# First attention: outputs moved from the eviction tile straight to the output product's operand, and normalised there

## The edit

Outputs no longer go through DRAM. Each head's 16 output rows go by DMA from the eviction tile straight into the SBUF tile that the output product reads; only the sums of the first 14 heads go to DRAM, and come back once, are inverted by VectorE and loaded as broadcast inverses into the buffer that held the modulation weights, and the outputs are scaled there, all in the scores stage. For the last two heads the values have 16 columns of ones, so that the sums come out of the product already broadcast over 16 rows; VectorE inverts the tile, and the inverses go by DMA from SBUF to SBUF. The last head's product is cut into two halves of the tokens, in two PSUM banks, of which the first is taken out before the product's end. The bias of the values becomes part of the gated output bias (by a small product in the projection stage), which GpSimd adds to the residual during the scores. The output stage is left with the last head's late scaling, the product by Wo, and one VectorE instruction that gates it and adds the residual.

```diff
@@ attn0_project
+                out.load(sp)
...
+                nc.vector.tensor_tensor(out.gbo[:], PS[:, MOD, 2 * MOD_COLS:2 * MOD_COLS + DC], out.bo[:], ALU.add).then_inc(mod_done, 1)
+                dve.wait_ge(mod_done, 5)
+                nc.vector.tensor_tensor(out.gbo[:], out.gbo[:], mod[:, 0, GA], ALU.mult).then_inc(mod_done, 1)
...
+                out.bias(PS[:, MOD, 2 * MOD_COLS:2 * MOD_COLS + DC])
@@ attn0_scores
+        def put(queue, buf, src, base, h, g, part, done):
+            dst, cols = blocks_of(buf, h, g, part)
+            rows = slice(32 * g + base, 32 * g + base + HD0)
+            queue.dma_start(dst, src[rows, cols].rearrange("f (i c) -> f i c", c=P)).then_inc(done, 16)
...
             def _(sp):
+                    if h == STORED - 1:
+                        for b in range(2):
+                            sp.wait_ge(o_out[b], N_OUT * STORED // 2)
+                        sp.dma_start(sums_of[:], pieces(core.sum_dram)).then_inc(sums_in, 16)
+                sp.wait_ge(inverted, 1)
+                sp.dma_start(pieces(core.recip_dram), sums_of[:]).then_inc(inverse_out, 16)
+                sp.wait_ge(inverse_out, 16)
+                for c, heads in enumerate((range(0, HPC), range(HPC, STORED))):
+                    n = S - WIN0
+                    src = core.recip_dram[heads.start:heads.stop, WIN0:S].unsqueeze(1).broadcast_to([len(heads), HD0, n])
+                    sp.dma_start(inverse[c][0:len(heads) * HD0, WIN0 - O_FIRST:], src).then_inc(inverse_in, 16)
+                sp.wait_ge(r_sb, 1)
+                for g in range(4):
+                    put_inverses(sp, STORED, g, range(0, 4), r14_out)
+                sp.wait_ge(r_sb, 2)
+                for g in range(4):
+                    put_inverses(sp, NH0 - 1, g, FIRST_HALF, early_inverses)
+                sp.wait_ge(r_sb, 3)
+                for g in range(3):
+                    put_inverses(sp, NH0 - 1, g, LAST_HALF, late_inverses)
...
             def _(pool):
                 def store(h):
                     pool.wait_ge(o_sb, h + 1)
+                    if h < STORED:
+                        dst = core.sum_dram[h].rearrange("(i g c) -> g i c", g=4, c=P)
+                        src = O[h % 2][HD0::32, :].rearrange("g (i c) -> g i c", c=P)
+                        pool.dma_start(dst, src).then_inc(o_out[h % 2], 16)
                     for g in range(4):
-                        i0 = first_block(g, 0)
-                        dst = core.o_dram[h].rearrange("f (i g c) -> g f i c", g=4, c=P)[g]
-                        src = O[h % 2][32 * g:32 * g + HD0 + 1, :].rearrange("f (i c) -> f i c", c=P)
-                        pool.dma_start(dst[:, i0:], src[:, i0:]).then_inc(o_out[h % 2], 16)
+                        put_values(pool, h, g, range(0, 4), o_out[h % 2])
...
+                    if h == RING:
+                        for c in range(DC):
+                            window = core.X[:, c, WIN0:S]
+                            nc.gpsimd.tensor_scalar(window, window, out.gbo[:, c:c + 1], None, ALU.add).then_inc(biased, 1)
+                pool.wait_ge(early_sb, 1)
+                for g in range(4):
+                    put_values(pool, NH0 - 1, g, FIRST_HALF, early_values)
+                pool.wait_ge(o_sb, NH0)
+                for g in range(2, 4):
+                    put_values(pool, NH0 - 1, g, LAST_HALF, late_pool)
...
             def _(dve):
+                dve.wait_ge(sums_in, 16)
+                nc.vector.reciprocal(sums_of[:], sums_of[:]).then_inc(inverted, 1)
+                dve.wait_ge(o_sb, STORED + 1)
+                nc.vector.reciprocal(R[0][:], O[STORED % 2][:]).then_inc(r_sb, 1)
+                dve.wait_ge(inverse_in, 16 * 2)
+                for c, rows in enumerate((slice(0, P), slice(0, (STORED - HPC) * HD0))):
+                    o = out.o[rows, c, WIN0 - O_FIRST:]
+                    nc.vector.tensor_tensor(o, o, inverse[c][rows, WIN0 - O_FIRST:], ALU.mult).then_inc(scaled, 1)
+                dve.wait_ge(pv_done, PAIRS * (NH0 - 1) + PAIRS // 2)
+                dve.wait_ge(o_out[1], N_OUT * STORED // 2)
+                at = half_of(FIRST_HALF)
+                nc.vector.tensor_copy(O[1][:, at], PS[:, OB, at]).then_inc(early_sb, 1)
+                nc.vector.reciprocal(R[1][:, at], PS[:, OB, at]).then_inc(r_sb, 1)
+                dve.wait_ge(o_sb, NH0)
+                at = half_of(LAST_HALF)
+                nc.vector.reciprocal(R[1][:, at], O[1][:, at]).then_inc(r_sb, 1)
...
+                nc.vector.tensor_tensor(o, o, inverse[1][rows, DONE_EARLY.start - O_FIRST:DONE_EARLY.stop - O_FIRST],
+                                        ALU.mult).then_inc(scaled, 1)
...
             def _(act):
-                    nc.scalar.copy(O[h % 2][:], PS[:, OB]).then_inc(o_sb, 1)
+                    last = h == NH0 - 1
+                    at = half_of(LAST_HALF if last else range(0, 4))
+                    nc.scalar.copy(O[h % 2][:, at], PS[:, LATE_B if last else OB, at]).then_inc(o_sb, 1)
...
+                act.wait_ge(o_sb, NH0)
+                for g in range(2):
+                    put_values(act, NH0 - 1, g, LAST_HALF, late_values)
+                act.wait_ge(r_sb, 3)
+                put_inverses(act, NH0 - 1, 3, LAST_HALF, late_inverses)
...
                 def values(h, kt):
+                    v = VU[h % RING][:, kt] if h < STORED else VL[h - STORED][:, kt]
+                    n_out = HD0 + 1 if h < STORED else BROAD
+                    parts = ((OB, FIRST_HALF), (LATE_B, LAST_HALF)) if h == NH0 - 1 else ((OB, range(0, 4)),)
-                    for g in range(4):
+                    for (bank, part), g in itertools.product(parts, range(4)):
...
+                        mm = nc.tensor.matmul(PS[32 * g:32 * g + n_out, bank, i0 * P:part.stop * P], v,
+                                              probs[:, g, i0:part.stop], start=(kt == 0), stop=(kt >= ends),
@@ attn0_out (new body)
+        def _(dve):
+            nc.vector.tensor_tensor(o, o, inverse, ALU.mult).then_inc(late, 1)
+            for u in range(WINDOW.n):
+                dve.wait_ge(o_ps, u + 1)
+                for c in range(DC):
+                    x = X[:, c, WINDOW.at(u)]
+                    nc.vector.scalar_tensor_tensor(x, PS[:, 2 * (u % 2) + c, 0:T], core.mod[:, 0, GA, c:c + 1], x,
+                                                   ALU.mult, ALU.add).then_inc(x_done, 1)
+        def _(pe):
+            for u in range(WINDOW.n):
+                if u == first_late:
+                    pe.wait_ge(late, 1)
+                wait(pe, x_done, DC * (u - 1))
+                for c in range(DC):
+                    for k in range(DC):
+                        mm = nc.tensor.matmul(PS[:, 2 * (u % 2) + c, 0:T], wo[:, k, c * P:(c + 1) * P], out.at(k, WINDOW.at(u)),
+                                              start=(k == 0), stop=(k == DC - 1))
+                mm.then_inc(o_ps, 1)
```

More of the change, by code:

```diff
@@ L573 @@
 QBLK0 = WIN0 // P
+O_FIRST = QBLK0 * P
 T0 = ALL.w
@@ L641, in constants, with __init__, load, at @@
         queue.dma_start(self.QS[p][at + PAD_ROW:at + STK, :].bitcast(F32).rearrange("o (a c) -> o a c", a=2), ones).then_inc(done, 16)
-def attn0_project(core, H, VV, W, wm_in_sbuf, wm_in, pad_row, one_rows, stacks):
+class Attn0Out:
+    def __init__(self, core, st):
+        sb = lambda n, sh: st.enter_context(core.nc.sbuf_tensor("a0o_" + n, sh, F32))
+        self.core = core
+        self.o = sb("o", [P, DC, S - O_FIRST])
+        self.wo, self.bv, self.bo, self.gbo = sb("wo", [P, DC, D]), sb("bv", [P, DC]), sb("bo", [P, DC]), sb("gbo", [P, DC])
+        self.w_in = core.sem("a0o_w_in")
+    def load(self, sp):
+        io = self.core.io
+        sp.dma_start(self.wo[:], io["woT"].rearrange("(k p) o -> p k o", p=P)).then_inc(self.w_in, 16)
+        sp.dma_start(self.bv[:], io["bv"]).then_inc(self.w_in, 16)
+        sp.dma_start(self.bo[:], io["bo"]).then_inc(self.w_in, 16)
+    def at(self, c, tokens):
+        return self.o[:, c, tokens.start - O_FIRST:tokens.stop - O_FIRST]
+    def bias(self, out):
+        nc = self.core.nc
+        for c in range(DC):
+            for k in range(DC):
+                mm = nc.tensor.matmul(out[:, c:c + 1], self.wo[:, k, c * P:(c + 1) * P], self.bv[:, k:k + 1],
+                                      start=(k == 0), stop=(k == DC - 1))
+        return mm
+def attn0_project(core, H, VV, W, wm_in_sbuf, wm_in, pad_row, one_rows, stacks, out):
     nc, io, PS = core.nc, core.io, core.PS
@@ L874, in attn0_scores @@
     o_out = [core.sem(f"a0s_o_out{b}") for b in range(2)]
-    N_IN, N_ROWS, N_MAX, N_OUT = 16 * 8, 16 * 6, 16 * 2, 16 * 4
+    biased, sums_in, inverted, inverse_out, inverse_in, scaled = (
+        core.sem("a0s_" + n) for n in "biased sums_in inverted inverse_out inverse_in scaled".split())
+    early_sb, r_sb, r14_out = (core.sem("a0s_" + n) for n in "early_sb r_sb r14_out".split())
+    early_values, early_inverses, late_values, late_inverses, late_pool = (
```

(95 more changed lines are left out.)

30 lines of the change are left out of this document (18 added, 12 removed).

## What the kernel has to compute

```python
Q = (x @ Wq.T + bq).reshape(b, s, H, hd)        # K and V in the same way
scores = (gt * scores_cross + (1.0 - gt) * scores_conv) * scale
attn = softmax(where(causal, scores, -inf))
out = einsum('bhqk,bkhd->bqhd', attn, V).reshape(b, s, H * hd)
return out @ Wo.T + bo
# and around it
x = x + ga * attention(layernorm(x) * (1 + ca) + sa)
h = layernorm(x) * (1 + cb) + sb                # input of the feed-forward that comes next
```

## Baseline

| what | before |
|---|---|
| time, median of 3 runs | 1668.45 us (1663.35 to 1732.71) |
| profiled execution: time, span of the slowest core | 1657.34 us, 1655.5 us |
| TensorE busy over the span | 1454.5 us (88%) |
| VectorE, ScalarE, GpSimd busy | 946.8, 652.2, 139.5 us |
| 175 to 570 us (scores): TensorE, VectorE, ScalarE, GpSimd busy | 384.86, 304.65, 261.23, 77.06 of 395 us |
| 574 to 602 us: TensorE, VectorE busy; DMA share | 0.69, 1.93 of 28 us; 0.24 |
| 602 to 628 us (output product): TensorE, VectorE busy | 15.94, 10.83 of 26 us |

### Profiler output for the unedited kernel

How to read it: one execution, slowest core, us unless ns; L and a number is a source line. 1 busy time by engine, 2 the same in 40 slices (tenths; PEclk the granted TensorE clock), 3 DMA queues, 4 the chain that set the end, 5 groups by cost and what they waited for, 6 DMA issues and landing times. The chain is left out here.

```text
span 1655.5 us, 31620 instructions; the slowest of 8 cores (1640.4 to 1655.5 us)
## 1 busy us (share of the span) xinstructions
PE 1454.5 (88%) x13140; PEld 1038.4 (63%) x13140; DVE 946.8 (57%) x1890; ACT 652.2 (39%) x1243; POOL 139.5 (8%) x234
## 2 busy tenths in 40 slices
PE   6699999999999837899998999987797799798978
PEld 2585444444444314899998999845685455485547
DVE  5458888888788126943449443375322455455545
ACT  2413666666666603211102111158332345424541
POOL 2100212121212200000000000000000000400022
PEclk9776999999999968999999999989898899899999
DMA  6273333232420031211102121020398300010000
GB/s 183 96 195 65 54 47 59 42 59 43 64 37 9 7 97 39 76 55 61 57 27 70 64 61 55 20 61 1 102 234 214 121 1 1 1 48 7 1 1 17
DMA packets 83446, 101.37 MB, mean 61 GB/s; under 512 B 22244, under 2 KB 66884, under 8 KB 81639
## 3 DMA queue, kind: packets, MB, share of 16 engines
q1 hardware_dynamic: 69490, 94.74, 23.1%
q0 software_dynamic: 9216, 2.18, 1.0%
q10 hardware_dynamic: 4630, 2.95, 0.7%
HBM read 85.72 MB, written 13.21 MB: 60 GB/s over the span
## 5 line engine op out<-in xcount | busy, mean ns | idle before, releaser
L1112 DVE TENSOR_REDUCE a0s_mx<-PS 128x1 f32<-128x512 f32 (+3 forms) x688 | 350.2, 564 | 68.8 <-PE PS L1167 62.4
L1142 ACT ACTIVATE a0s_PT<-PS 128x1024 f32<-128x1024 f32 (+1 forms) x208 | 201.4, 993 | 103.8 <-PE PS L1190 99.8
L1167 PE MATMUL PS<-a0s_KS,a0s_QS 49*128 49x512 f32 (+3 forms) x688 | 218.0, 432 | 2.0 <-PEq L685 2.0
L1206 PE MATMUL PS<-a0s_PT,a0s_VU 128*17 128x384 f32 (+3 forms) x1856 | 191.8, 430 | 0.4 <-ACT a0s_PT L1142 0.4
L1190 PE MATMUL PS<-a0s_QS,a0s_KS 51*128 51x512 f32 (+3 forms) x640 | 164.3, 419 | 2.1 <-ACT a0s_PT L1142 1.9
L1167 PEld LDWEIGHTS PS<-a0s_KS,a0s_QS 49*128 49x128 f32 x688 | 115.9, 200 | 71.6 <-DVE a0s_mx L1112 55.4
L1425 PE MATMUL PS<-f_B,f_w_hi 128*128 128x420 f32 x384 | 138.3, 360 | 16.9 <-DVE f_tmp L1514 8.9
L1466 ACT ACTIVATE f_tmp<-PS,f_sh 128x420 f32<-128x420 f32 x64 | 39.2, 612 | 256.1 <-PE PS L1427 256.1
L1427 PE MATMUL PS<-f_B,f_w_lo 128*128 128x420 f32 x384 | 137.0, 357 | 0.0
L1426 PE MATMUL PS<-f_B,f_w_hi 128*128 128x420 f32 x384 | 136.6, 356 | 0.0
L1427 PE MATMUL PS<-f_A,f_w_lo 128*128 128x420 f32 x320 | 113.0, 353 | 0.0
(11 more groups left out here) (250 smaller groups left out, 2457.3 us busy)
## 6 DMA issues: line engine op xcount, KB each, us to landing
strip<-kpad SPq DMA_DIRECT2D x32, 600.0 KB, 6.7
f_raw<-in_h SPq DMA_DIRECT2D x32, 512.0 KB, 3.5
a0s_QS<-q_parts SPq DMA_DIRECT2D x29, 256.0 KB, 5.2
k_parts<-a0p_parts SPq DMA_DIRECT2D x16, 256.0 KB, 4.5
q_parts<-a0p_parts SPq DMA_DIRECT2D x8, 512.0 KB, 6.9
f_raw<-in_w SPq DMA_DIRECT2D x16, 256.0 KB, 2.6
a0s_KS<-k_parts SPq DMA_DIRECT2D x29, 128.0 KB, 5.5
a0s_QS<-q_parts SPq DMA_DIRECT2D x29, 128.0 KB, 5.4
```

What stands on the lines that cost most here:

```text
L1112: nc.vector.tensor_reduce(mx[h % 2][:, q, 2 * j + half:2 * j + half + 1], ps[:, 0:width(q, j, half)], AX_X, ALU.max).then_inc(p1_read, 1)
L1142: nc.scalar.activation(pt[:, :, lo:(qc + 1) * T0], PS[:, at:at + 2, lo - qc * T0:T0], ACT.Exp).then_inc(exp_done, 1)
L1167: nc.tensor.matmul(ps[:, 0:w], QS[h % RING][tile(half, STK), q * P:(q + 1) * P], KS[h % RING][tile(half, STK), j * T0:j * T0 + w], start=n ...
L1206: mm = nc.tensor.matmul(PS[32 * g:32 * g + HD0 + 1, OB, i0 * P:T0], VU[h % RING][:, kt], probs[:, g, i0:], start=(kt == 0), stop=(kt >= ends),
```

## A guess before measuring

No engine was taken to bound the end of the first attention, but a chain of stores, waits and reloads. 24.5 us earlier, against 2 us for the cut head and 1 us for the bias, gave net 22 us: 1645 us, range 1631 to 1659.

## Measured

The edit saved 1.4% of the run time.

The changed kernel takes 1641.61 us (1639.49 to 1642.82) where the kernel before takes 1665.9 us: a ratio of 0.9859, 95% interval 0.9833 to 0.9886. The medians lie 24.3 us apart; the ratio leaves out the slowest execution of the kernel before, of 1732.71 us, and without it the gain is 23.5 us, or 1.4%. The profiled execution took 1641.98 us.

The account below looks back on a forecast made before the run.

Parts of the forecast that it names:

- The round trips off the path: End of the first attention: both round trips leave the path behind the last product; projection starts near 584, not 603.5 us.
- The lean output stage: Output projection: first tile 5.7 us, others 3.1 us each without waits, about 15.5 us, then 1.5 us for the last addition.
- The end of the scores block: Behind the last product: half copy 0.4 us, reciprocal 1.8, issues and landing about 5; block ends near 582.5 us.
- The last head cut in two: Last head's products: up to 64 more passes at 54 ns, partly hidden behind the exponentials, so 2 us of cost.
- The bias in the projection stage: Projection stage: the bias costs 1 us.
- GpSimd late with the maxima, the way to the other side: Scores: GpSimd splits the maxima late and delays every head by some 1.5 us, giving about 1672 us; called unlikely.
- The gain forecast up to the next normalisation's first product: After the output stage: the normalisation starts near 602.5 us instead of 627.0, 24.5 us earlier.

## Looking back

### Why the prediction was right, and where its steps missed

The prediction was 1645 us, 22 us of gain; measured were 1641.61 us and 24.3 us between the medians. (22 us below the 1668.45 us then known would be 1646.5 us.) The main cause is the one it named: behind the last product of the scores stood a chain of stores, reloads and an inversion, and the change moved it under the work of the last two heads. From that last product to the end of the output stage the eight cores took 50.1 us on average before and take 25.8 us after.

**The round trips off the path: right.** The forecast moved the first output product 19.5 us forward (from 603.5 us to near 584). Counted from the last product of the scores it came after 29.0 us and comes after 10.7 us, 18.3 us less. Runs that undid parts show what it is made of. With the sums of only the last two heads sent by DRAM again, the whole stretch of 25.8 us became 32.0 us; with only the outputs stored to DRAM and loaded again it became 30.5 us; with both, 36.3 us; with the broadcast inverses loaded tile by tile beside the outputs as well, 38.7 us. So of the 24.3 us between 25.8 and 50.1, runs put back 12.9. (That the medians of the times also differ by 24.3 us is chance, as other stages changed too.) The other 11.4 us no run isolates. The traces place them: in the kernel before, the sums of all heads came back only behind the block's end, so that the tile loads began 17.6 us after the last product, against 10.8 us in the run of 38.7 us, which is 6.8 us of the 11.4. From there to the first output product the kernel before took 1.9 us more, and from that product to the stage's end 2.7 us more; each tile had only one of two buffers there and a bias to add, but that these make the 4.6 us is argued and not shown.

The Trainium skill, on its page "DMA: Bandwidth & Descriptors", section "Anatomy of one DMA — SWDGE (gpsimd) path", puts a fixed cost of about 2 us on a DMA that GpSimd issues, most of it the receipt from the memory written, and calls DRAM the heaviest. The traces agree with the 2 us for small transfers, but an order of the memories does not show in them: 16 KB from GpSimd landed in 1.8 us in SBUF, and in 1.7 us in DRAM in the run with the outputs stored there. The larger stores of the kernel before, of 25.5 KB, took 3.6 us.

**The lean output stage: not the cause.** The prediction counted the output stage at 15.5 us of products and 1.5 us of addition, because the waits between tiles would go. (Its own rows, one tile of 5.7 us and three of 3.1 us, add up to 15.0 us.) Measured are 13.7 and 1.3 us. That it is the reloads and not the shorter end was tested: the kernel before with the gate and the addition in one instruction and without biases still took 20.8 us from the first product to the stage's end, against 21.1 us; its tiles went on waiting for their inverses.

**The end of the scores block: missed.** The forecast let the block end 7.8 us behind the last product (574.7 to 582.5), with GpSimd's two stores no costlier than the other transfers, and the projection start 1.5 us later. (The terms that it named, 0.4, 1.8 and about 5 us, add up to 7.2 us.) The last transfers had indeed landed and the sync queue was done at 6.3 us. But GpSimd, whose own stores had landed by 3.8 us, drains for 6.60 us from there on before it joins the barrier, and the block ended at 10.5 us. With the last head's values issued by the sync queue it ended at 8.3 us. The forecast had read the stores' landing and not the drain, which in the kernel before was 1.37 us.

**The last head cut in two: over-priced.** 2 us were set down; from the last maximum to the last product the cores took 32.2 us before and 32.3 us after. That the additional passes fall into time in which the products wait for exponentials is the likely reason; no run tried it. The whole scores stage did grow by 2.2 us, but 1.7 us of this lie ahead of the last maximum, where TensorE ran at 1.2 GHz for 62.2 us instead of 58.5 us; the kernel before with the lean output stage, whose scores stage the edit leaves alone, had 61.3 us there and was 1.4 us longer too, so this part is not put down to the change.

**The bias in the projection stage: about right.** 1 us was set down; the stage grew by 1.6 us, with the loads of the output weights and biases that moved there in it.

**GpSimd late with the maxima, the way to the other side: did not come.** GpSimd's longest wait for a head's maxima is 15.0 us after, 13.0 us before; its stores are shorter (about 0.5 us each instead of 1.1 us).

**Two effects outside the sum.** The normalisation behind the output stage became 1.2 us shorter. TensorE now comes out of 13.9 us of unbroken products and 2.65 us of rest. The columns of these two lines are the window, its length, the busy time of PE, PEld, DVE, ACT and POOL, the granted clock, the DMA share and GB/s. The first three microseconds of the normalisation, the kernel before, core 4:

```profile
627.00:630.00 3.00, 2.99 (x5) 1.55 (x6) 0.00 (x0) 1.25 (x1) 0.00 (x0) 0.50 0.62 177
```

and the changed kernel, core 1:

```profile
607.90:610.90 3.00, 3.00 (x9) 1.70 (x10) 1.09 (x2) 1.43 (x2) 0.00 (x0) 1.00 0.63 177
```

The granted clock is 0.50 before (1.2 GHz) and 1.00 after (2.4 GHz): 5 products begin in the first window and 9 in the second. Before, TensorE had stood still for 1.65 and 2.90 us between the last tiles and for 3.74 us behind them. Not every core did so: in these three microseconds the clock was 1.00 on two cores before and on six after. On each of these eight, in either kernel, the normalisation took 17.6 us from barrier to barrier, and on the other eight, whose clock fell, 19.0 to 20.4 us; so the 1.2 us go with the clock.

The long convolution, 540 us later and untouched by the diff, became 3.5 us longer, and is at 96.1 to 98.1 us in all six kernels that carry the change or most of it, while the kernel before with the lean stage has 92.0 us. The loss lies in the first quarter of its 4608 products, which ends at 26.1 us before and 29.9 us after (means of the cores). Waits of TensorE over that stage, core 0, before and after:

```profile
PE PS L1790 <- DMA strip<-kpad: 6.1, 10, 2.2
PE PS L1790 <- issue: 3.2, 2, 1.7
```

```profile
PE PS L1885 <- DMA strip<-kpad: 6.5, 9, 2.1
PE PS L1885 <- issue: 6.1, 4, 2.6
```

The waits for strips are as before; those for nothing that the profile names ("issue") have nearly doubled on this core, and grew from 3.5 to 6.3 us in the first quarter as means of the eight, 2.8 of its 3.8 us. On core 0 such pauses (two before, four after) stand 126 to 128 products apart, in the first pass through the stage's loop, and each ends 1.3 to 1.5 us after a piece of 16,384 bytes has arrived on the instruction queue. Before, one of these pieces had landed 2.5 us ahead of the stage. The clock may have a part too: in the first quarter TensorE was granted 1.2 GHz for 5.8 us before and for 10.8 us after (means of the eight). On core 0 after the change the granted clock fell again to 0.50 at 11.1 and 17.9 us into the stage, next to the two longest pauses, of 2.3 and 2.6 us. No run separates the pauses from the clock. The Trainium skill, on "Advanced Engine Details and Errata", section "ISA Cache", speaks of lines of 16 KB or 256 instructions; 127 products with their weight loads are 254 instructions, so the trace agrees with it. That the changed program, with 60 products more ahead of it, cuts this loop at other places is read from the traces and was not tried by a run.

The gain forecast up to the next normalisation's first product (24.5 us) was nearly the measured one (24.2 us), and that was in part luck, as terms that erred in both directions cancelled: GpSimd's drain held the block's end 4 us longer than the rest of it, the other transfers and the barrier took 3 us less than forecast (7.8 and 1.5 us against 6.3 and 0.2), and the output products with their addition 2 us less. Outside this stretch, too, errors stand against each other: the last head's halves cost next to nothing instead of 2 us, and the long convolution, which the forecast did not reckon with, took 3.5 us more.

### What to carry to other kernels

Where a stage begins with data that the stage before has only just stored, count the landings in a row behind the last producing instruction: here the engines stood idle through them, and sending all but the last piece early was worth far more than making the stage leaner (the lean stage alone gained 0.9 us of the 24.3). When the tail has become short, look at what each engine still does ahead of the barrier, and give the last small stores to a queue that has nothing to clear up. Judge such a change in the stretch between two events of the trace, since a program that is longer elsewhere can pay a few microseconds in a stage that nobody touched.

### What was unexpected of the hardware

GpSimd's drain at the end of a block in which it issued DMAs has a length that is the same on all eight cores and does not depend on whether these have long landed or on whether they went to SBUF or DRAM. Within the changed kernel and its variants it grows with their number:

```
kernel                              GpSimd DMAs in the block   drain, us
before (and with the lean stage)                          64        1.37
late values off GpSimd                                    74        6.11
the change; outputs by DRAM                               80        6.60
last two heads' sums by DRAM                              82        6.77
both by DRAM; inverses by tile                            82        6.76
```

74, 80 and 82 transfers give 82.5 ns each. The 64 of the kernel before give 21.4 ns each; those were stores of 17 rows of up to four blocks that occupied GpSimd for about 1.1 us apiece, against 0.5 us for the small ones. Why the rate differs stays open.

Loads that are to hide need time too: the broadcast inverses of 14 heads, 1470 KB, were issued at 557.9 us on core 1 and waited for until 574.0 us, so that VectorE came to the last head's first half at 577.6 us, with only 3.6 us of products left; there was room, but not much.
